# Other slots for ScalarE's and VectorE's work in an attention step, and a last chunk finished by VectorE

**Profiler page.** The page is one execution under the profiler, slowest core; times in us unless marked ns, Lnnn a source line. Parts: engine busy times, 40 slices in busy tenths (PEclk is TensorE's granted clock), DMA queues, the critical chain, the costliest instruction groups (busy, mean ns, idle before and its releaser), DMA issues.

```text
span 677.8 us, 12577 instructions
## 1 busy us (share of the span) xinstructions
PE 635.9 (94%) x4618; PEld 383.3 (57%) x4618; DVE 440.8 (65%) x868; ACT 353.7 (52%) x582; POOL 361.6 (53%) x456
## 2 busy tenths in 40 slices
PE   7769989999999999989999999999999999999995
PEld 6646455555544444334444444578846885488842
DVE  4978777666777888865565567566674667466622
ACT  3554666666655655555344442367623773267610
POOL 5785567776674555554355545977532343224321
PEclk9999999999999999989999999999999999999999
DMA  9454334333233333443115100000001000000001
GB/s 226 110 141 122 106 100 122 88 80 79 80 97 96 84 90 81 126 133 102 32 31 141 32 0 1 38 26 1 1 17 48 1 1 1 32 32 1 1 16 46
DMA packets 55644, 43.44 MB, mean 64 GB/s; under 512 B 31200, under 2 KB 45600, under 8 KB 55584
## 3 DMA queue, kind: packets, MB, share of 16 engines
q1 hardware_dynamic: 51072, 36.19, 19.3%
q0 software_dynamic: 3232, 6.29, 3.2%
q10 hardware_dynamic: 1280, 0.16, 0.2%
HBM read 26.77 MB, written 12.71 MB: 58 GB/s over the span
## 4 chain that ended last, share of the span: by engine, by line
PE 72%; DVE 12%; POOL 5%; issue 5%; ACT 5%; DMA 1%; SPq 0%; POOLq 0%; ACTq 0%; DVEq 0%
PE PS L1668 20%; PE PS L1718 11%; PE PS L1534 10%; PE PS L1546 7%; PE PS L1567 7%; PE PS L1489 4%; DVE rowmax L1129 3%; PE PS L1406 3%; PE PS L1507 2%; DVE REG_W L1056 1%; PE PS L1491 1%; ACT REG_P L805 1%; PE PS L1510 1%; PE PS L1558 1%; PE PS L1435 1%
## 5 line engine op out<-in xcount | busy, mean ns | idle before, releaser
L805 ACT ACTIVATE REG_P<-PS,kscale 128x512 f32<-128x512 f32 x160 | 107.1, 690 | 88.5 <-PE PS L1507 52.8
L1129 DVE TENSOR_REDUCE rowmax<-PS 128x1 f32<-128x512 f32 (+3 forms) x176 | 108.7, 632 | 62.8 <-PE PS L1491 62.5
L1668 PE MATMUL PS<-OT,REG_W 128*128 128x256 f16 x1152 | 132.1, 273 | 1.6 <-ACT STK L906 1.2
L1668 PEld LDWEIGHTS PS<-OT,REG_W 128*128 128x128 f16 x1152 | 112.0, 98 | 18.2 <-issue 2.5
L577 POOL TENSOR_SCALAR_AFFINE_SELECT REG_P<-REG_P 128x256 f32<-128x256 f32 (+1 forms) x160 | 59.7, 378 | 74.3 <-ACT REG_P L805 73.7
L1489 PE MATMUL PS<-STK 96*128 96x512 f16 (+3 forms) x256 | 64.6, 304 | 6.2 <-DVE rowmax L1129 4.4
L1546 PE MATMUL PS<-WoT,OT 128*128 128x512 f32 x128 | 64.9, 601 | 1.0 <-DVE REG_W L1072 0.6
L1567 PE MATMUL PS<-OT,REG_W 128*128 128x512 f16 x256 | 59.5, 379 | 0.0
L1718 PE MATMUL PS<-REG_P 128*128 128x512 f16 x192 | 57.1, 379 | 0.4 <-POOL REG_P L715 0.4
L1718 PE MATMUL PS<-STK,REG_P 128*128 128x512 f16 x192 | 57.1, 379 | 0.0
L710 POOL TENSOR_TENSOR REG_P<-w_e,REG_P 128x512 f16<-128x512 f32 x24 | 27.8, 1158 | 45.9 <-ACT REG_P L937 45.9
(11 more groups left out here) (189 smaller groups left out, 1248.5 us busy)
## 6 DMA issues: line engine op xcount, KB each, us to landing
REG_W<-in_L_attn_x SPq DMA_DIRECT2D x32, 256.0 KB, 2.9
STK<-SX SPq DMA_DIRECT2D x48, 128.0 KB, 3.0
STK<-SK SPq DMA_DIRECT2D x48, 128.0 KB, 3.4
SX<-REG_W SPq DMA_DIRECT2D x16, 256.0 KB, 3.3
SK<-REG_W SPq DMA_DIRECT2D x16, 256.0 KB, 2.3
out_x<-WoT SPq DMA_DIRECT2D x16, 256.0 KB, 2.0
REG_W<-in_L_ffn_w_gate POOLq DMA_DIRECT2D x4, 512.0 KB, 3.4
REG_W<-in_L_ffn_w_up POOLq DMA_DIRECT2D x4, 512.0 KB, 3.5
```

Source lines behind the costliest of these rows:

```text
L805: act.activation(prob[:, n % 2, k, :], bank(2 + v % 2), ACT.Exp, scale=kscale[:, 2:3])\
L1129: dve.tensor_reduce(rowmax[:, n % 2, heads[0]:heads[-1] + 1, s], PS[:, u % 2, 0:len(heads) * w].rearrange("p (i c) -> p i c", c=w), AX.X, ...
L1668: last = pe.matmul(dst[:, m, :].rearrange("p (s t) -> p s t", t=P), w(m, kk), xs(kk, part), start=(start and m + kk + part == 0), stop=(m ...
```

**Old kernel.**

| what | value |
|---|---|
| time, median of 3 executions (lowest to highest) | 680.3 us (679.56 to 680.72) |
| the profiled execution: its time, its span | 679.52 us, 677.8 us |
| busy share of the span: TensorE, VectorE, ScalarE, GpSimd | 94%, 65%, 52%, 53% |
| TensorE busy in the stretch from 99 to 115 us (one step) | 14.73 of 16.00 us |
| granted TensorE clock in that stretch | 1.00 of full speed |
| setup: VectorE's wait just before its product at 23.61 us (L1056), for TensorE | 0.53 us |
| last tile: GpSimd's variance plus epsilon (L700), power (L703), shift (L705) | 0.46, 0.57, 0.26 us |
| last tile: ScalarE's normalisation (L889), VectorE's residual (L1288) | 0.81, 0.69 us |

**Computes.**

```python
# x: 4 sequences x 512 tokens x 512; 16 heads of 32, latent 128; int8 feed-forward of 2048
def block(x):
    x = x + layernorm(attention(layernorm(x)))
    return x + layernorm(ffn(layernorm(x)))
def attention(x):                      # per head
    c = layernorm(xh @ Wdkv.T) * g + b # the key latents
    q = xh @ (Wq @ Wuk.T)
    w = softmax(causal(q @ c.T / sqrt(128)))
    o = (w @ (c @ Wuv)) @ Wo_h.T
    return concat(o) @ Wo.T + bo
def ffn(x):
    return ((silu(x @ Wg * sg) * (x @ Wu * su)) @ Wd) * sd
```

**Modification.** ScalarE's layer norm of tiles 8 and up (`ln`) moves from slot 1 to slot 3 of the same step, and its rounding to half precision of tiles 7 and up (`x_high`) from slot 9 to slot 3 of the next step; both stand behind the exponential of that slot. VectorE's product for tiles 8 and up moves from slot 5 to slot 4, ahead of the row maximum of slot 5. In setup TensorE's first product of leftovers moves from slot 10 to slot 4 of the next step, behind the Gram matrix of the next tile. In the last chunk VectorE adds epsilon, subtracts the mean, and scales and adds the residual in one instruction; GpSimd only takes the power and ScalarE does nothing there.

```diff
--- before.py
+++ after.py
@@ -370,6 +370,8 @@
         y_stats = sem("y_stats")
         y_pool = sem("y_pool")
         y_rstd = sem("y_rstd")
+        y_centred = sem("y_centred")
+        y_last_stats = sem("y_last_stats")
         y_ln = sem("y_ln")
         out_ready = sem("out_ready")
         chunk_stored = sem("chunk_stored")
@@ -697,6 +699,9 @@
                         sum_s3(2, 0)
                         sum_s3(2, 1)
                     wait_apart(pool, y_stats, t + 1, tally)
+                    if c == BATCH - 1:
+                        pool.tensor_tensor(st[:, 9:10], st[:, 8:9], halfneg[:, :], ALU.pow).then_inc(y_rstd, 1)
+                        continue
                     pool.tensor_scalar(st[:, 8:9], st[:, 7:8], EPS, None, ALU.add).then_inc(y_pool, 1)
                     pool.wait_ge(y_pool, t * 2 + 1)
                     pool.wait_ge(y_ln, t + 1)
@@ -871,8 +876,9 @@
                 n, k = divmod(slot - B_AT, ASLOTS)
                 if 0 <= n < QUADS and k < B_COUNT:
                     exps(n, k)
-                projection(slot, [(1, 0, since(1, ln)), (0, 7, key_high), (6, 2, value_raw), (8, 1, since(1, xT)),
-                                  (9, 1, since(1, x_high)), (9, 3, scaled_xT)])
+                projection(slot, [(1, 0, lambda t: ln(t) if 1 <= t < LEAD else None), (3, 0, since(LEAD, ln)),
+                                  (3, 2, since(EARLY_LOW, x_high)), (0, 7, key_high), (6, 2, value_raw), (8, 1, since(1, xT)),
+                                  (9, 1, lambda t: x_high(t) if 1 <= t < EARLY_LOW else None), (9, 3, scaled_xT)])
                 k, rest = divmod(slot - WO_AT - 1, 2)
                 if rest == 0 and 0 <= k < GROUPS:
                     output_weights(k)
@@ -963,8 +969,6 @@
                         copy_u3(n)
                     if j:
                         high1(n - 1, j - 1)
-            for u in range(CTILES):
-                y_out(BATCH - 1, u)
 
 
         @block.vector
@@ -1243,7 +1247,7 @@
                     if j == A_COUNT - 1:
                         negmax(n)
                 projection(slot, [(0, 0, since(2, x_shift)), (0, -1, since(EARLY, x_stats)),
-                                  (1, -1, since(EARLY, x_aggregate)), (2, -1, since(EARLY, x_var_eps)), (1, 7, key_low), (5, 2, product),
+                                  (1, -1, since(EARLY, x_aggregate)), (2, -1, since(EARLY, x_var_eps)), (1, 7, key_low), (4, 2, since(PAIRED, product)), (5, 2, lambda t: product(t) if t < PAIRED else None),
                                   (6, 2, variance), (6, 2, var_eps)])
                 projection(slot, [(7, 3, leftovers), (7, 2, query_weights),
                                   (8, 1, lambda t: x_low(t) if t < EARLY_LOW else None)])
@@ -1288,6 +1292,13 @@
                     dve.tensor_tensor(f_out[:, u, :], f_y[:, u % 2, :],
                                       x1[:, bass.ds(t, 1), :].rearrange("p a e -> p (a e)"), ALU.add)\
                         .then_inc(out_ready, 1)
+
+                def add_scaled(u):
+                    t = c * CTILES + u
+                    dve.wait_ge(y_rstd, t + 1)
+                    dve.wait_ge(y_centred, u + 1)
+                    dve.scalar_tensor_tensor(f_out[:, u, :], f_y[:, u % 2, :], small[:, u % 2, 73:74], x1[:, t, :],
+                                             ALU.mult, ALU.add).then_inc(out_ready, 1)
 
                 dve.wait_ge(chunk_stored, c + 1)
                 for u in range(CTILES):
@@ -1300,6 +1311,14 @@
                     dve.wait_ge(y_read, t + (1 + PRIMED))
                     dve.bn_stats(st[:, 0:6], f_y[:, u % 2, :]).then_inc(y_chain, 1)
                     wait_apart(dve, y_chain, t + 1, tally)
+                    if c == BATCH - 1:
+                        dve.bn_aggr(st[:, 6:8], st[:, 0:6]).then_inc(y_last_stats, 1)
+                        dve.wait_ge(y_last_stats, u + 1)
+                        dve.tensor_scalar(st[:, 8:9], st[:, 7:8], EPS, None, ALU.add).then_inc(y_stats, 1)
+                        dve.tensor_scalar(f_y[:, u % 2, :], f_y[:, u % 2, :], st[:, 6:7], None, ALU.subtract)\
+                            .then_inc(y_centred, 1)
+                        add_scaled(u)
+                        continue
                     dve.bn_aggr(st[:, 6:8], st[:, 0:6]).then_inc(y_stats, 1)
                     if u:
                         add_residual(u - 1)
@@ -1307,7 +1326,8 @@
                         operand_differences(c + 1)
                     if FIRST <= c + 1 < BATCH and u == 1:
                         operand_low(c + 1)
-                add_residual(CTILES - 1)
+                if c + 1 < BATCH:
+                    add_residual(CTILES - 1)
 
             def add_c22(n):
                 dve.wait_ge(w_u3_copied, n + 1)
@@ -1623,8 +1643,7 @@
                 n, j = divmod(slot, ASLOTS)
                 if 0 <= n < QUADS:
                     scores(n, j)
-                projection(slot, [(3, 2, gram_values), (7, 1, since(1, xln_T)), (8, 3, scaled_T), (10, 6, keys), (10, 2, lambda t: leftovers(t) if t == 0 else None),
-                                  (4, 3, since(1, leftovers))])
+                projection(slot, [(3, 2, gram_values), (7, 1, since(1, xln_T)), (8, 3, scaled_T), (10, 6, keys), (4, 3, leftovers)])
                 k, rest = divmod(slot - WO_AT, 2)
                 if rest == 0 and 0 <= k < GROUPS:
                     output_weights(k)
```

**Effect.** About level: a run takes 0.4% less time than it did.

The changed kernel takes 677.54 us (median of 10, 675.85 to 678.61) where the kernel before takes 679.94 us (median of 10, 678.55 to 681.66). The ratio is 0.996, with a 95% interval of 0.9946 to 0.9974, so 2.7 us less (1.8 to 3.7 us). Measured once more beside the experiments, the ratio was 0.9943 (0.9921 to 0.9965), 3.9 us less (2.4 to 5.4 us). The profiled execution of the change spans 674.7 us, 3.1 us less than that of before.

A forecast was written before the change was run, and what follows sets the result against it. In attention TensorE runs nearly without gaps, waiting for short ScalarE and VectorE hand-overs; a serial tail follows the last matmul. Terms: -1.6 - 0.5 - 0.8 - 0.3 + 1.3 - 0.2 = -2.1 us, so 678.2 us (676.0 to 680.4).

The forecast's parts named there:

- The tail: Serial work after the last matmul: fewer GpSimd and ScalarE operations, centring hidden beside the power, 1.6 us less.
- Setup: Before attention: VectorE's wait of 0.53 us disappears, 0.5 us less.
- Step 0: First attention step: the normalisation, 0.82 us, leaves the chain ahead of ScalarE's copies, 0.8 us less.
- Step 1: Second attention step: slot 3 has no exponential yet, 0.3 us less.
- Steps 2 to 7: Attention: transposes 0.7 to 0.8 us later, about 0.5 us regained at slot 9; net 0.2 us more per step, 1.3 us for six.
- The earlier product: VectorE's product in attention: brings nothing; the row maximum's 0.6 us delay to slot 7's scores hides under the other delay.
- Steps 8 and 9: Last attention steps with moved work: without the normalisation they give 0.2 us back.

**Why the prediction was right, and which terms were mis-sized.**

The measured time (677.54 us) lies 0.7 us from the predicted 678.2 us, and the change is faster, as forecast. Not every term held. (A step is one turn of the attention loop; lengths of steps are distances between the same VectorE instruction, the negation of the row maxima, in neighbouring steps.)

- **Main cause.** The largest term, and the only one that every trace shows alike, is the tail after the last matmul: 5.10 us with the old last chunk, 3.52 us with the new one, 1.58 us less. At full clock setup is 0.6 us shorter and step 0 0.64 us, and the attention steps behind it lose 1.0 us, so attention as a whole almost cancels.
- **The tail: right.** The prediction said 1.6 us, with the centring hidden beside the power; 1.58 us.
- **Setup: right at full clock, and perhaps worth more.** The prediction took away VectorE's wait of 0.53 us for TensorE. At full clock the chain of VectorE's products is 0.6 us shorter (25.94 to 25.36 us). In the times the new order of TensorE's products in setup counts for more: added alone to the kernel before it brought the median from 681.04 to 679.09 us (1.95 us, interval 0.3 to 3.5 us); the change without it took 1.74 us more than the change with it. The prediction says nothing of TensorE's clock, and a fall of it can cost more than the whole term: where it fell here, VectorE's next product came 6.89 us after the first instead of 5.05 us. In the old order TensorE stands idle for 3.13 us, and in three of four traces the granted clock then fell to its lower level (0.54 of full speed over 4 us); the next Gram matrix took 3.62 us, not 2.05 us. The page "TensorE: Matmul & The Clock Gate" of the Trainium skill, in its Part 1, says that a gate sets TensorE's clock by how busy the engine has been of late. The three falls behind the idle 3.13 us agree with it. The trace of the kernel before has the same idle time and a full clock, so this idle time alone does not decide. And the new order did not rid the traces of falls: it has none at that place, but others before 64 us, with 9.3 us at the lower level in the mean of seven traces against 9.4 us in four with the old order. So 0.6 us is shown, and what the times hold beyond it is open.
- **Step 0: right, a bit too large.** ScalarE's normalisation of tile 8 stood ahead of its copy of an output weight, and 0.8 us less was forecast from moving it behind; with that move alone the trace shows 0.64 us. (The time of that kernel fell by 1.8 us, 0.7 to 3.0 us; the trace does not explain the rest.)
- **Step 1: wrong.** 0.3 us less was forecast because no exponential stands in slot 3 there. The step took 13.19 us in both, so nothing that sets its length waited for the work that moved.
- **Steps 2 to 7: right in mechanism and size.** The forecast was a TensorE 0.7 to 0.8 us late at the transposes, since normalisation and rounding stand ahead of the value copy, and 0.5 us won back where the rounding leaves slot 9. Measured in step 3: 0.69 us and 0.49 us. The working took the normalisation's whole length, 0.82 us, though ScalarE begins the next instruction 0.71 us after it; the two pieces take 1.22 us, not 1.34 us, and the slack is 0.56 us. With the normalisation back in slot 1 steps 4 to 6 took 14.90 us instead of 15.50 us; with the rounding back in slot 9 the wait of 0.55 us for the exponential returned. The distances of steps 2 to 7 grew by 1.74 us, not 1.3 us, but the mark that ends step 7 stands ahead of what step 7 wins back: counted with that (0.40 us) the six lost 1.34 us. In step 1 there was nothing to win back, since TensorE there waits for GpSimd (0.55 us before, 0.57 us after), and so the distance of step 2 grew by the full 0.72 us.
- **The earlier product: right for steps 2 to 7.** VectorE's product, moved ahead of a row maximum, was forecast to change nothing. With it back in slot 5 these steps didn't change, as it hides under the wait for the value copy.
- **Steps 8 and 9: a bit too small.** 0.2 us less was forecast, 0.73 us measured. Of this 0.40 us is what step 7 wins back; 0.33 us remains, in the one step behind it that still has a rounding. The prediction does not say what it set against the 0.5 us of a rounding; the delayed row maximum costs 0.10 us in step 8 (14.77 us with the product back, 14.87 us with it early) and nothing in step 9.

The terms at full clock add up to -1.58 - 0.6 - 0.64 + 1.74 - 0.73 = -1.8 us, the prediction's to -2.1 us; step 1 accounts for most of the difference. The times gave -2.7 us (1.8 to 3.7 us less) and, measured once more, -3.9 us (2.4 to 5.4 us less). So by the second measurement's interval at least 0.6 us is in no term that a trace shows, and that the time came out so near the forecast owes something to luck. The 3.1 us between the two profiled spans must not be taken for the change's worth: 1.70 us of them come from a fall of the clock at 300 us in the one execution of before, and the rest is the tail (1.58 us) and setup with step 0 (0.75 us), less the 1.0 us that attention lost.

**What to carry to other kernels.**

Moving an instruction on an engine that is far from full still costs where the next one in its queue feeds the bottleneck: add up what stands ahead of that one, subtract the slack that the trace shows, and do it once for each move. Here the rounding alone fitted into the slack ahead of the value copy and the normalisation with it did not: with the rounding moved and the normalisation of all tiles left in its old place the kernel took 675.17 us, against 677.54 us for the whole change. Filling a gap of TensorE's with work that is ready was worth 0.6 us here. Before more is credited to it because the clock does not fall there, look whether the fall comes elsewhere: here it came 20 to 30 us later. And where a step's length is measured from mark to mark, ask on which side of the mark the gain lies. A serial chain at the very end is worth shortening by moving the short pieces to the engine that has the data.

**What the runs showed of the hardware.**

- The same program meets a fall of the granted clock in one execution and not in the next. All eleven traces have TensorE idle for 1.42 us before a score at the end of attention. A window of one execution of the whole change, and then the same window of another, behind that wait (TensorE's busy time first, the granted clock third from the end):

```profile
300.00:304.00 4.00, 4.00 (x24) 1.63 (x17) 2.99 (x7) 2.19 (x5) 3.40 (x7) 1.00 0.30 83
```

```profile
300.00:304.00 4.00, 3.03 (x18) 0.81 (x18) 3.81 (x11) 2.13 (x4) 2.41 (x5) 0.65 0.42 133
```

  In the first the stretch from VectorE's negation of the row maxima in the last attention step to its first row of the last tile takes 370.77 us, in the second 372.43 us. Five of the eleven traces have this fall, with old and new parts alike, and the stretch is 1.7 us longer each time. With differences of 1 us between kernels, single spans say little here; distances between one repeated instruction in undisturbed stretches agree to 0.1 us from trace to trace.
- VectorE subtracts a mean from 128x512 in f32 in 0.48 us, while it adds two such operands (the residual in the old last chunk) in 0.69 us. The page "VectorE: DVE Perf Modes" of the Trainium skill, in its section on the perf-mode tier table, has the first kind of operation at twice the rate of the second for f32 in SBUF. The trace agrees in the direction, with a factor of 1.4; a fixed part in both times would account for the rest, which no run here shows.
